# Masking future keys of a chunked state-space layer: a GpSimd select after the exponential in place of a mask matmul before it

## What was changed

The mask product, its matrix and its identity go. The exponential now leaves 1 (the exponent is 0) at future keys, and GpSimd sets these to 0 in place with an affine select over the 128x512 decay, after `to_end` and before `ce`; `to_end` reads the last column, where no key is in the future. VectorE waits for the select (`dec_rdy`) in place of the exponential (`dec_exp`). Three small set-up operations go with the mask.

```diff
@@ decays(n), GpSimd
                 wait(pool, xs_rdy, n - 1)
                 pool.tensor_tensor(to_end[:, n % 2, :], decay[:, :, P - 1], dt_c[:, half, c, :], ALU.mult)\
                     .then_inc(end_rdy, 1)
+                pool.wait_ge(end_rdy, n + 1)
+
+                pool.affine_select(out=decay[:, :, :], in_=decay[:, :, :], compare_op=ALU.is_ge, fill=0.0,
+                                   base=0, pattern=[[0, H], [1, P]], channel_multiplier=-1).then_inc(dec_rdy, 1)
                 pool.wait_ge(car_exp, n + 1)
                 wait(pool, y_ps, n)
@@ scores(n), TensorE
-                pe.matmul(B_D[:, :], ident_r[:, :], flat(never[:, :, :]), start=True, stop=False)
                 pe.wait_ge(r_rdy, n + 1)
                 for i in range(2):
-                    last = pe.matmul(B_D[:, :], strict[:, :], flat(r_hl[:, i, :, :]), start=False, stop=i == 1)
+                    last = pe.matmul(B_D[:, :], strict[:, :], flat(r_hl[:, i, :, :]), start=i == 0, stop=i == 1)
@@ attention(n), VectorE
                 dve.wait_ge(s_ps, n + 1)
-                dve.wait_ge(dec_exp, n + 1)
+                dve.wait_ge(dec_rdy, n + 1)
@@ set-up
-            pool.memset(never_f[:, :], 0.0).then_inc(zeroed, 1)
-            pool.affine_select(out=never_f[:, :], in_=never_f[:, :], compare_op=ALU.is_ge, fill=NEVER,
-                               base=0, pattern=[[1, P]], channel_multiplier=-1).then_inc(masks, 1)
-            dve.tensor_copy(ident_r[:, :], ident[:, :]).then_inc(ones_rdy, 1)
-            dve.tensor_copy(never[:, :, :], never_f[:, :].rearrange("p (a q) -> p a q", a=1)
-                            .to_broadcast([P, H, P])).then_inc(ones_rdy, 1)
```

More of the change, by code:

```diff
@@ L25 @@
 EPS = 1e-5
-NEVER = -1e30
 F_MLP, F_FFN = 1792, 1376
@@ L91, in build @@
         strict = sb("strict", [P, P], F32R)
-        ident_r = sb("ident_r", [P, P], F32R)
-        never_f = sb("never_f", [P, P])
-        never = sb("never", [P, H, P], F32R)
         ones = sb("ones", [P, P], F32R)
@@ L232, in build @@
         bxt_ps, bx_rdy = sem("bxt_ps"), sem("bx_rdy")
-        r_rdy, s_ps, d_ps, e_ps, dec_exp, car_exp, end_rdy = map(
-            sem, ("r_rdy", "s_ps", "d_ps", "e_ps", "dec_exp", "car_exp", "end_rdy"))
+        r_rdy, s_ps, d_ps, e_ps, dec_exp, dec_rdy, car_exp, end_rdy = map(
+            sem, ("r_rdy", "s_ps", "d_ps", "e_ps", "dec_exp", "decay_rdy", "car_exp", "end_rdy"))
         att_mul, att_d, ce_rdy, xs_rdy = map(sem, ("att_mul", "att_d", "ce_rdy", "xs_rdy"))
@@ L363, in _ @@
             pool.memset(state[:, :, :], 0.0).then_inc(zeroed, 1)
-            pool.wait_ge(zeroed, 8)
+            pool.wait_ge(zeroed, 7)
             pool.affine_select(out=tri[:, :], in_=tri[:, :], compare_op=ALU.is_ge, fill=0.0,
@@ L390, in _ @@
                                    pair_hi[:, 0, j, :, :].bitcast(F32), ALU.subtract).then_inc(signal, 1)
-            pool.wait_ge(masks, 4)
+            pool.wait_ge(masks, 3)
             pool.wait_ge(consts_in, CONSTS * 16)
@@ L592, in scores @@
                     pe.wait_ge(dt_sum, 1)
-                    pe.wait_ge(ones_rdy, 4)
+                    pe.wait_ge(ones_rdy, 2)
                 if n == 2:
                     pe.wait_ge(dt_sum, 3)
-                pe.matmul(B_D[:, :], ident_r[:, :], flat(never[:, :, :]), start=True, stop=False)
                 pe.wait_ge(r_rdy, n + 1)
                 for i in range(2):
-                    last = pe.matmul(B_D[:, :], strict[:, :], flat(r_hl[:, i, :, :]), start=False, stop=i == 1)
+                    last = pe.matmul(B_D[:, :], strict[:, :], flat(r_hl[:, i, :, :]), start=i == 0, stop=i == 1)
                 last.then_inc(d_ps, 1)
@@ L1264, in taps @@
                 if half == 0 and m == 0:
-                    dve.wait_ge(zeroed, 8)
+                    dve.wait_ge(zeroed, 7)
                 for k in range(HALO):
@@ L1487, in _ @@
             x_norm(CPH + 1)
-            dve.wait_ge(masks, 4)
+            dve.wait_ge(masks, 3)
             dve.tensor_copy(strict[:, :], strict_f[:, :]).then_inc(ones_rdy, 1)
-            dve.tensor_copy(ident_r[:, :], ident[:, :]).then_inc(ones_rdy, 1)
             dve.tensor_scalar(ones[:, :], strict_f[:, :], 0.0, 1.0, ALU.mult, ALU.add).then_inc(ones_rdy, 1)
-            dve.tensor_copy(never[:, :, :], never_f[:, :].rearrange("p (a q) -> p a q", a=1)
-                            .to_broadcast([P, H, P])).then_inc(ones_rdy, 1)
             dve.wait_ge(aexp_rdy, 1)
```

## The program it belongs to

```python
cs = jnp.cumsum(a, axis=-1)                       # a = dt * A, per chunk and head
tri = jnp.tril(jnp.ones((Q, Q), bool))
Ldec = jnp.where(tri, jnp.exp(cs[..., :, None] - cs[..., None, :]), 0.0)
Xdt = Xc * dtc[..., None]
att = jnp.einsum('bchqn,bchkn->bchqk', Cc, Bc) * Ldec
Yd = jnp.einsum('bchqk,bchkp->bchqp', att, Xdt)
...
Yo = jnp.einsum('bchqn,bchpn,bchq->bchqp', Cc, prev, jnp.exp(cs))
Y = Yd + Yo
```

## The kernel as it stood

| | |
|---|---|
| median of 3 runs | 558.29 us (557.32 to 558.57) |
| the profiled execution | 558.21 us, span 556.5 us |
| TensorE matmuls busy | 530.8 us (95%) |
| VectorE busy | 446.8 us (80%) |
| ScalarE busy | 332.8 us (60%) |
| GpSimd busy | 125.1 us (22%) |
| mean granted TensorE clock | 0.979 of full speed |

### One profiled run, no edit

One profiled execution on the slowest core, in us unless ns is written; L12 is line 12 of the kernel. 1 busy time (PEld: TensorE's weight loads), 2 busy tenths in 40 slices (PEclk: granted clock), 3 DMA queues, 4 the chain that ended last, 5 costly groups with the idle time before them and its releaser, 6 DMA issues.

```text
span 556.5 us, 8848 instructions
## 1 busy us (share of the span) xinstructions
PE 530.8 (95%) x3280; PEld 468.0 (84%) x3280; DVE 446.8 (80%) x629; ACT 332.8 (60%) x522; POOL 125.1 (22%) x199
## 2 busy tenths in 40 slices
PE   5998999799899999999999999999999999999993
PEld 4886777677688899999999999999999989899982
DVE  3796697677777898977997989879978998988855
ACT  4678656665475566555558576545576565575642
POOL 5579677156420000000032000000400000140003
PEclk7898999899999999999999999999999999999997
DMA  7421321110030333333322223333332124322602
GB/s 256 137 81 55 117 75 39 57 58 1 16 137 0 115 114 114 114 114 114 113 93 99 51 102 113 115 115 114 114 108 82 48 95 161 113 78 96 207 2 75
DMA packets 13723, 53.02 MB, mean 95 GB/s; under 512 B 2160, under 2 KB 2160, under 8 KB 10608
## 3 DMA queue, kind: packets, MB, share of 16 engines
q1 hardware_dynamic: 13680, 52.46, 27.3%
HBM read 50.35 MB, written 2.10 MB: 94 GB/s over the span
## 4 chain that ended last, share of the span: by engine, by line
PE 83%; POOL 7%; DVE 5%; issue 2%; ACT 1%; DMA 1%; SPq 0%; POOLq 0%; DVEq 0%; ACTq 0%
PE bank L517 25%; PE bank L519 25%; PE bank L518 25%; POOL dv L420 1%; PE bank L524 1%; POOL dv L414 1%; PE bank L609 1%; PE bank L623 1%; DVE xbc L1268 1%; PE bank L619 1%; POOL dv L421 1%; DMA resid<-in_x 1%; PE bank L605 1%; PE bank L599 1%; PE bank L629 1%
## 5 line engine op out<-in xcount | busy, mean ns | idle before, releaser
L468 POOL TENSOR_SCALAR rstd<-mv 128x1 f32<-128x1 f32 x16 | 6.2, 390 | 357.9 <-DVE mv L1561 356.8
L517 PE MATMUL bank<-t_hi,pair_hi 128*128 128x256 f32 x276 | 78.1, 283 | 1.9 <-issue 0.9
L517 PE MATMUL bank<-act_hi,pair_hi 128*128 128x512 f32 (+1 forms) x216 | 79.1, 366 | 0.2 <-DVE act_lo L1257 0.2
L519 PE MATMUL bank<-t_hi,pair_lo 128*128 128x256 f32 x276 | 77.0, 279 | 0.0
L518 PE MATMUL bank<-t_lo,pair_hi 128*128 128x256 f32 x276 | 76.8, 278 | 0.0
L517 PE MATMUL bank<-down_hi,g_hl 128*128 128x512 f32 x196 | 76.7, 391 | 0.1
L519 PE MATMUL bank<-down_hi,g_hl 128*128 128x512 f32 x196 | 76.7, 391 | 0.0
L518 PE MATMUL bank<-down_lo,g_hl 128*128 128x512 f32 x196 | 76.6, 391 | 0.0
L518 PE MATMUL bank<-act_lo,pair_hi 128*128 128x512 f32 (+1 forms) x216 | 75.1, 348 | 0.0
L519 PE MATMUL bank<-act_hi,pair_lo 128*128 128x512 f32 (+1 forms) x216 | 74.8, 346 | 0.0
L999 ACT ACTIVATE down_hi<-down_raw 128x1024 fp32r<-128x1024 f32 (+1 forms) x23 | 24.0, 1042 | 71.3 <-PE bank L519 71.3
(11 more groups left out here) (185 smaller groups left out, 1359.9 us busy)
## 6 DMA issues: line engine op xcount, KB each, us to landing
raw<-in_units SPq DMA_DIRECT2D x24, 1024.0 KB, 4.8
down_raw<-in_downs SPq DMA_DIRECT2D x22, 512.0 KB, 3.3
pair_raw<-in_pairs SPq DMA_DIRECT2D x16, 512.0 KB, 3.3
resid<-in_x SPq DMA_DIRECT2D x8, 256.0 KB, 6.1
down_raw<-in_firsts_w SPq DMA_DIRECT2D x8, 256.0 KB, 3.6
out<-resid SPq DMA_DIRECT2D x8, 256.0 KB, 3.3
ln_b<-in_ln SPq DMA_DIRECT2D x2, 256.0 KB, 4.8
down_raw<-in_downs SPq DMA_DIRECT2D x1, 256.0 KB, 2.8
```

What stands on the lines that cost most here:

```text
L468: pool.tensor_scalar(rstd[:, t:t + 1], mv[:, t, 1:2], EPS, None, ALU.add)\
L517: pe.matmul(dst, w_hi, m_hi, start=start, stop=False, skip_group_check=shared)
L519: return pe.matmul(dst, w_lo, m_hi, start=False, stop=stop, skip_group_check=shared)
```

## Measured

Run time went up by 1.1%.

The kernel with the select took 564.02 us (median of 4, 563.44 to 564.85) against 558.38 us (median of 4, 557.32 to 558.57) before: 5.6 us slower, a ratio of 1.0107 with a 95% interval of 1.0092 to 1.0122. The direction was as forecast, the size twice the 2.8 us of the sum and outside the range. The profiled execution took 564.27 us, its span is 562.5 us (before 558.21 and 556.5 us).

What follows compares the result with a forecast made beforehand. The prediction took TensorE, almost without pause from 54 to 137 us, as the bound, its order tied to VectorE and ScalarE. It summed 2.5 + 0.5 + 0.7 - 0.9 = +2.8 us to 561.1 us, range 558.4 to 563.6.

Steps and rivals of the forecast that it cites:

- the 2.8 us of the sum: Whole kernel: the predicted net slowdown, 2.5 + 0.5 + 0.7 - 0.9 = +2.8 us, giving 561.1 us.
- VectorE's products wait for the select and so for GpSimd's queue: Attention products of each chunk: they wait for GpSimd's select, estimated at 0.9 to 1.2 us; chunk 1's start 4 us later.
- the stall of the next item: TensorE near 69.85 us: waits about 2.5 us for a bank that ScalarE empties only after VectorE's delayed dt sum.
- 0.5 + 0.7 - 0.9: Other terms: 0.5 us lowered clock, 0.7 us to_end and select before the last products, less 0.9 us of TensorE matmuls.
- TensorE stalls by 2.5 us in chunk 2, behind conv taps and the dt sum, plus 0.5 us at a lower clock, and this stays to the end: Second half's first conv tile: taps 3 us later delay the dt sum and TensorE's bank; 2.5 us, perhaps 0.5 us more.
- In the last chunks TensorE sets the pace; only the very last products lose some 0.7 us: Four of the last five chunks run at TensorE's pace; to_end and select cost 0.7 us before the last chunk's products.
- The mask product is worth 0.9 us: TensorE, four of the last five chunks: one matmul fewer per chunk, 4 x 0.23 = 0.9 us gained.

## Review

### Why the direction was right and the size wrong

The main cause: VectorE's attention products now wait for GpSimd's queue, and in the last chunks this closes a loop. The products of a chunk wait for the select; the select stands in GpSimd's queue behind tri*a (of the next chunk) and the residual add of an earlier chunk; these stand behind a norm factor that waits for VectorE's hid, the sum of the layer's output and the residual; and hid comes after the attention products of the chunk before. The step from one chunk's products to the next grew from 8.06 and 9.05 us to 10.87 and 10.85 us, the last products came 4.8 us later, and so did the last state product on TensorE. With this wait alone (for the small GpSimd operation in front of the select, and with the mask product kept and no select in the program) the kernel took 563.10 us against 558.34 us: 4.8 of the 5.6 us, with steps of 10.14 and 10.17 us (one of its four executions took 560.81 us, at a mean granted clock of 0.989 where the others had 0.977). With the select run into an unused tile and no wait it took 559.65 us, +1.3 us. With the mask product taken away and nothing in its place it took 557.46 us, -0.9 us. The three parts add up to +5.2 us of the measured +5.6 us. They were measured apart, with intervals of 3.2 to 5.6, 0.9 to 1.9 and 0.4 to 2.1 us, and that they add up in the changed kernel isn't shown.

Step by step:

- *VectorE's products wait for the select and so for GpSimd's queue.* Right as a mechanism. Its cost was put in the wrong place, and so the direction is in part luck: without the stall of the next item the other terms, 0.5 + 0.7 - 0.9, come to +0.3 us. The select was estimated at 0.9 to 1.2 us and takes 0.64 us undisturbed, 0.80 us on average; in the last chunks it makes a step some 0.7 us longer than the wait alone does.
- *TensorE stalls by 2.5 us in chunk 2, behind conv taps and the dt sum, plus 0.5 us at a lower clock, and this stays to the end.* Wrong in size, and it did not stay. The products of chunk 1 began 2.9 us later rather than 4, the taps ran in 2.32 us instead of 3.28 us, and TensorE's projection started 0.8 us later. By 103 us the kernel was 0.2 us ahead of the one before, since taps (VectorE's steps of the conv) that stand on the chain there took 4.2 us instead of 5.0 us.
- *In the last chunks TensorE sets the pace; only the very last products lose some 0.7 us.* This is the step that failed. VectorE's steps of 9.05 us in the last chunks of the kernel before were already longer than TensorE's 8.0 us, so a delay there was not hidden; and I counted the queue once, for the last chunk, instead of following it from one chunk's hid into the next chunk's select. It measured 4.8 us at the last products (4.6 us of it from the fifth chunk's products on), and 1.6 us more at the granted clock of 0.72 behind a wait of 3.0 us. That the 1.6 us belong to the change isn't shown: with the mask product taken away and no select, the profiled execution lost 1.5 us at the same place at a clock of 0.74, behind a wait of 2.56 us.
- *The mask product is worth 0.9 us.* 0.9 us was measured by itself, with an interval from 0.4 to 2.1 us. That it comes from the last chunks isn't shown.

That the order of the queue matters, and not only the amount of work, is shown by the same kernel with tri*a of the last two chunks placed earlier on GpSimd: 562.04 us, 3.9 us over the kernel before instead of 5.6 us, with steps of 9.4 us. Moving the residual add (1.28 us) out of the loop instead brought nothing (564.82 us): it fell beside an add on VectorE in the same loop, which then took 1.80 us instead of 0.69 us. What stays open is where the 1.3 us of the select into an unused tile lie (its profiled execution shows 0.4 us of them, from an add on VectorE that took 1.48 us instead of 0.77 beside GpSimd), and in which chunks the removed product pays.

### What to carry to other kernels

When an operation moves to another engine, write down that engine's queue around it and ask of each entry ahead of it what it waits for: if one of them waits for the engine that will now wait, the two run in lockstep, and the price is every entry between, and not the moved operation alone (here 1.8 and 2.8 us in two steps for a 0.64 us select). Compute the step of such a loop per iteration and compare it with the pace of the engine that seems to set the time; here one loop was already 9.05 us against 8.0 us, which the 95% busy share of TensorE over the whole span did not tell. A test that costs one line is to change the wait alone and leave the work as it was.

### What was not expected of the hardware

With GpSimd's residual add moved one chunk later, two adds ran side by side on VectorE and GpSimd, each with two SBUF inputs, and VectorE's took 1.80 us instead of 0.69 us; on GpSimd the to_end of 128x4 elements took 0.19 to 0.20 us with VectorE idle and 0.64 to 0.66 us beside VectorE's norm (`normed`) or its add of the skip term, and the select 0.63 to 0.64 us alone and up to 1.16 us beside the conv taps. TensorE's granted clock stayed at 1.00 (2.4 GHz) behind the wait of 2.54 us ahead of the last state product before, and in the stretch behind the wait of 3.0 us after it was 0.72 on average: the same 22 matmuls took 6.2 us instead of 4.6 us, with the 128x512 ones 0.43 us apart in place of 0.23 us (1.2 GHz) until the clock rose again. With VectorE's wait alone changed, TensorE waited 2.29 us there and the granted clock was 0.73; with the mask product taken away and nothing in its place, 2.56 us and 0.74; with the select run into an unused tile, 2.91 us, and the clock stayed at 1.00. So the length of that one wait by itself doesn't tell the cases apart.
